# A written table of places for the attention's side units in place of a greedy schedule

## What was changed

The greedy placement and its weights are removed. A string gives, for each of the 160 steps, the letters of the units in slot 0 and slot 1 (a comma between them); each letter takes the next unit of its kind in the order of `wanted()`. The units themselves, their number, the steps, the lags and the buffers are as before.

```diff
-def weight_of(unit):
-
-    if unit[0] == "coarse":
-        return 0.3 + 1.1 * coarse_keys(unit) / HALF
-    return {"maxima": 0.4, "output": 2.0, "turn": 0.6, "router": 1.0}.get(unit[0], 1.2)
...
+KINDS = {"key": "k", "query": "q", "coarse": "c", "maxima": "m", "value": "v", "output": "o", "return": "o", "denominators": "d",
+         "norm": "n", "turn": "t", "router": "w"}
+PLACES = (
+    "qk, ,q , qk, q,c c,c v,cvc d,cmc q,c ,mdc cc, qc, c,ccd ,mc c,q ,mc "
+    "dc,c ,qc c,d m,c ccc,qc c,d m,c c,c c,c d,co cc, d, ,om c,c ,cc o, "
+    "c,c o, ccd, cko,c ,mc q,cc c,c , c, ,dccc c,q m,c ,cc ,c q,m c,c "
+    "ccd, c,q c,cc , mn,n cc, ,cc d, cc, ,ck c,qc c,q c, mc, cd, c,cvc "
+    "q,mc c,k c,c v, m, ,c dc, ,q , c,c ,c c,q m,c d, ,c co, "
+    "mk,c ,k v, c,dc ,oo q, qc,d o,mc cc,qv o,m dc, cq,cc d, cc,mcc ,cq cc,dc "
+    ",mc q, cc,d ,mc cc,cc d, mq,c cc,c cd,c oc,c q, d, m, c,c o, o,cc "
+    "o, c,o cd,t cc,t ,mc c,c ,c c, c,d ,cc , ,mc qc, c,c c,c ,q "
+    "cc, dmc, c,w c, ,cc c, ,dc c,q ,m c,c ,c ,c , c,d cc,c , "
+    ",mcc ,c c, ,cc ,c d, c, m, , , ,o ,d o, o, , ,"
+)
+
+
 def schedule():
-
 
 
     elsewhere = set(late_units()) | {("key", 0, 0), *(("query", h) for h in range(3)), *(("value", 0, i) for i in range(2)),
                                      *(unit for h in range(3) for unit in coarse_units(h) + [("maxima", h)])}
-    items = [item for item in wanted() if item[2] not in elsewhere]
-    at = [[[] for _ in range(PARTS)] for _ in range(STEP_COUNT)]
-    slots = [(s, part) for s in range(STEP_COUNT) for part in range(PARTS)]
-    spans = [HALF - first_query(s) * (not is_double(s)) for s, _ in slots]
-    ends = [0]
-    for span in spans:
-        ends.append(ends[-1] + span)
-    placed = {unit: -LOW_LAG - 1 for unit in elsewhere}
-    slot_of, credit = {unit: -MAXIMA_SLOTS for unit in elsewhere}, 0.0
-
-    def ready(due, earliest, unit, s, part):
-        if s < earliest:
-            return False
-        if unit[0] in ("key", "query"):
-            ropes = [step for other, step in placed.items() if other[0] in ("key", "query")]
-            if len(ropes) >= ROPES and s < ropes[-ROPES] + LOW_LAG - COS_LAG:
-                return False
-        if unit[0] == "coarse":
-            b, qc, gp, _ = PAIRS[unit[1]]
-            needs = [("query", unit[1]), ("key", 2 * b + (qc if unit[3] else 0), gp)]
-            if at[s][part] and at[s][part][-1][0] == "coarse":
-                return False
-            return all(n in placed and s >= placed[n] + HIGH_LAG + 1 for n in needs)
-        if unit[0] == "maxima":
-            return all(n in placed and PARTS * s + part >= slot_of[n] + MAXIMA_SLOTS for n in coarse_units(unit[1]))
-        if unit[0] == "router":
-            return all(("turn", 0, half) in placed and s > placed["turn", 0, half] + 2 for half in range(2))
-        if unit[0] == "output":
-            return unit[1] < 3 or all(("denominators", unit[1] * SPAN_PAIRS + 2 * unit[2] + k) in placed for k in range(2))
-        if unit[0] == "query" and PAIRS[unit[1]][0] or unit[0] in ("key", "value") and unit[1] >= 2:
-            return all(("norm", 1, half) in placed for half in range(2))
-        return True
-
-    for n, (s, part) in enumerate(slots):
-        rate, total = 0.0, 0.0
-        for due, _, unit in items:
-            total += weight_of(unit)
-            end = min(max((due + 1) * PARTS, n + 1), len(slots))
-            rate = max(rate, total / (ends[end] - ends[n]))
-        credit = min(credit, 1.0) + rate * spans[n]
-        while True:
-            item = next((item for item in items if ready(*item, s, part)), None)
-            if item is None or (credit < weight_of(item[2]) / 2 and s < item[0]):
-                break
-            credit -= weight_of(item[2])
-            placed[item[2]], slot_of[item[2]] = s, n
-            at[s][part].append(item[2])
-            items.remove(item)
-    assert not items, items
+    left = {letter: [] for letter in KINDS.values()}
+    for _, _, unit in wanted():
+        if unit not in elsewhere:
+            left[KINDS[unit[0]]].append(unit)
+    at = [[[left[letter].pop(0) for letter in part] for part in step.split(",")] for step in PLACES.split(" ")]
+    assert not any(left.values()) and len(at) == STEP_COUNT
     return at
```

## The program it belongs to

```python
def _attention(x, wq, wk, wv, wo, cos, sin, causal_bias):
    q = (x @ wq).reshape(b, s, NH, HD).transpose(0, 2, 1, 3)   # k, v alike, with NKV heads
    q = q * c + _rot_half(q) * sn                              # k alike
    scores = jnp.einsum('bhqd,bhkd->bhqk', q, k) / jnp.sqrt(jnp.asarray(HD, x.dtype))
    scores = scores + causal_bias
    attn = jax.nn.softmax(scores, axis=-1)
    out = jnp.einsum('bhqk,bhkd->bhqd', attn, v)
    return out @ wo
...
for l in range(L):
    x = jnp.clip(x + _attention(_rms(x, ln1_w[l]), ...), -100.0, 100.0)
    x = jnp.clip(x + _moe(_rms(x, ln2_w[l]), ...), -100.0, 100.0)
```

## The kernel as it stood

| | |
|---|---|
| median of 3 runs | 3437.09 us (3429.57 to 3439.58) |
| profiled execution, time / span | 3430.86 us / 3428.7 us |
| TensorE matmuls busy (share of the span) | 3020.1 us (88%) |
| VectorE | 2217.5 us (65%) |
| ScalarE | 1649.3 us (48%) |
| GpSimd | 1613.5 us (47%) |
| mean granted TensorE clock | 0.957 |

### Its profile

One profiled execution on the slowest core, in us unless ns is written; L12 is line 12 of the kernel. 1 busy time (PEld: TensorE's weight loads), 2 busy tenths in 40 slices (PEclk: granted clock), 3 DMA queues, 4 the chain that ended last, 5 costly groups with the idle time before them and its releaser, 6 DMA issues. The chain is left out here.

```text
span 3428.7 us, 53078 instructions
## 1 busy us (share of the span) xinstructions
PE 3020.1 (88%) x18216; PEld 1655.8 (48%) x18216; DVE 2217.5 (65%) x4574; ACT 1649.3 (48%) x2175; POOL 1613.5 (47%) x1618
## 2 busy tenths in 40 slices
PE   5777766989989998999988989899899899999998
PEld 2213223444445864444447744444458644444477
DVE  6436335785775557767775667858746578677654
ACT  3784873445545335455543344455443344554431
POOL 0000005667655227677652255776542276776521
PEclk9998987999999999999999999999999999999999
DMA  2000002001000111001000120010001200100011
GB/s 57 2 5 7 3 24 56 17 20 26 17 14 19 39 55 26 17 20 32 7 17 28 41 53 17 20 28 14 10 19 48 55 17 17 32 20 11 4 33 48
DMA packets 87080, 85.40 MB, mean 25 GB/s; under 512 B 17824, under 2 KB 64032, under 8 KB 86816
## 3 DMA queue, kind: packets, MB, share of 16 engines
q1 hardware_dynamic: 86816, 82.02, 9.3%
HBM read 36.35 MB, written 2.10 MB: 11 GB/s over the span
## 5 line engine op out<-in xcount | busy, mean ns | idle before, releaser
L1137 ACT ACTIVATE probs<-banks 128x1024 f32<-128x1024 f32 (+1 forms) x512 | 496.9, 971 | 497.8 <-PE banks L1238 475.3
L1057 POOL TENSOR_TENSOR prob_sum<-prob_sum,probs 128x512 f32<-128x512 f32 (+2 forms) x512 | 612.0, 1195 | 17.7 <-POOL prob_sum L1057 17.6
L923 DVE TENSOR_TENSOR prob_sum<-prob_sum,probs 128x512 f32<-128x512 f32 (+2 forms) x512 | 461.0, 900 | 142.0 <-PE banks L1258 70.3
L1258 PE MATMUL banks<-probs,values 128*64 128x512 f32 (+3 forms) x2560 | 507.7, 493 | 0.0
L563 DVE TENSOR_REDUCE earlier<-banks 128x1 f32<-128x512 f32 x512 | 328.2, 681 | 155.0 <-PE banks L765 154.9
L1064 POOL TENSOR_TENSOR mixed<-mixed,recip 128x512 f32<-128x512 f32 x128 | 167.4, 1308 | 484.0 <-ACT recip L661 484.0
L765 PE MATMUL banks<-k_hi,q_hi 64*128 64x512 f32 (+3 forms) x1536 | 319.5, 412 | 41.0 <-ACT q_hi L538 13.3
L565 DVE CUSTOM_DVE_ANT_0 unused<-banks,causal 128x128 f32<-128x128 f32 (+3 forms) x512 | 229.8, 486 | 192.1 <-PE banks L765 184.6
L1045 POOL TENSOR_SCALAR_AFFINE_SELECT probs<-probs 128x256 f32<-128x256 f32 x448 | 255.3, 583 | 152.3 <-ACT probs L1137 147.1
L1228 PE MATMUL banks<-q_hi,k_hi 64*128 64x512 f32 (+2 forms) x1536 | 289.1, 399 | 35.9 <-PEq L436 15.2
L522 POOL TENSOR_TENSOR swapped<-swapped,sin 128x512 f32<-128x512 f32 x160 | 221.0, 1381 | 209.0 <-DMA swapped<-raw 209.0
(11 more groups left out here) (186 smaller groups left out, 5058.2 us busy)
## 6 DMA issues: line engine op xcount, KB each, us to landing
swapped<-raw SPq DMA_DIRECT2D x640, 64.0 KB, 2.0
wgu<-in_wg_dram SPq DMA_DIRECT2D x64, 128.0 KB, 2.1
wgu<-in_wu_dram SPq DMA_DIRECT2D x64, 128.0 KB, 2.3
wd<-in_wd_dram SPq DMA_DIRECT2D x64, 128.0 KB, 2.3
shift<-maxrow SPq DMA_DIRECT2D x256, 2.0 KB
wq<-in_wq_pairs_dram SPq DMA_DIRECT2D x4, 512.0 KB, 3.6
wo<-in_wo_pairs_dram SPq DMA_DIRECT2D x4, 512.0 KB, 3.7
mixed<-in_x_dram SPq DMA_DIRECT2D x2, 512.0 KB, 5.1
```

The source lines that it names most:

```text
L923: dve.tensor_tensor(to, to, m.probs[s % PROBS][:, 0, column:column + HALF - q0], ALU.add).then_inc(m.s_add_v, 1)
L1057: pool.tensor_tensor(to, to, m.probs[s % PROBS][:, 1, column:column + HALF - q0], ALU.add).then_inc(m.s_add_p, 1)
L1137: act.activation(to[:, :, q0:HALF], scores[:, :].rearrange("p (k q) -> p k q", k=2)[:, :, q0:HALF], ACT.Exp, scale=1.0 / math.sqrt(HD)).th ...
L1258: mm = pe.matmul(heads[i * HD:(i + 1) * HD, q0:HALF], m.values[k_slot(kh)][:, (kt + x) % 4, g * HD:(g + 1) * HD], probs[:, i, column:colum ...
```

## On the chip

The edit saved 3.7% of the run time.

With the table the kernel takes 3309.26 us (median of 4 runs, 3303.55 to 3311.7) against 3438.34 us beside it: a ratio of 0.9625, 95% interval 0.9609 to 0.9641.

What follows compares the result with a forecast made beforehand. The prediction took TensorE to bound the attention stage, so that only its idle time could return: 3437 us, less 70 of waits at the transposition, plus 25 at bunched coarse products, about 3392 us, between 3345 and 3440.

Steps and rivals of the forecast that it cites:

- TensorE bounds the attention: Attention stage: TensorE busy 88, 97 and 94 of 100 us in three stretches, so unit order can return only its idle time.
- waits at the transposition of the maxima: Transposition of the maxima (L812): TensorE waits 106 us for VectorE's last reductions, the largest named part of its idle time.
- the distance: Transpositions two half steps behind their pair's last coarse product wait for VectorE; the table puts two thirds well over that minimum.
- 70 us of waits gone: Transposition of the maxima: two thirds of the 106 us of waits go, about 70 us, nearly all on the path.
- 25 us given back by bunched coarse products: Coarse products: 120 slots holding two or three wait for VectorE to release banks, about 0.2 us each, some 25 us.
- The other side: Bunched coarse products: each of 120 slots waits 1.0 us, 120 us in against 70 gone, about 3487 us; slower had 0.17.

## Review

### Why the prediction was wrong

The prediction was 3392 us, between 3345 and 3440: 70 us of TensorE's waits at one small product would go, and 25 us would be given back at others. Measured were 3309.26 us, against 3438.34.

**The main cause.** The table makes TensorE idle 87 us less over the four attentions (168.6 to 81.3), and its products 39 us faster, since half-speed time fell from 139 to 49 us; 126 of the 129 us are these two. Nearly all of the idle time that went, 86 us, stood at the transposition of the row maxima, for which VectorE must first reduce all coarse products ahead of it. VectorE takes its work in one fixed order; in the table's order it reaches the reductions that TensorE needs next in time. It has no less to do: it was busy 1547 us in the attentions before and 1559 after. This is a property of the places of all kinds of units together: with the projections' places alone the kernel was 1.14% faster, with those of the coarse products and transpositions alone 0.15%, of the denominators and outputs alone 0.44% slower, with projections and coarse products 2.52% faster, and with all 3.75%.

**Right: TensorE bounds the attention, and its waits at the transposition of the maxima were the largest thing to win.** They fell from 106.0 to 20.4 us.

**Wrong: the reason for these waits.** A step of the attention has two slots for such units, a half step each. The prediction took the distance, two half steps between the last coarse product of a pair of heads and the transposition of its maxima, as the cause, and sized the gain by the share of the pairs for which the table has more. The trace of before speaks against it: 28 of 29 pairs stood at two half steps, and ten of them had nearly all the waiting in the attentions, 94 of 96 us. In the table seven pairs still stand there, and six of these wait 0.0 us. With the transpositions alone moved back in the old order the waits stayed at 107.8 us and the kernel became 0.79% slower. With the transpositions of the table moved up to the old distance it was still 2.39% faster than before, and 45 of the 129 us were lost: distance is worth about a third, on top of the order. What goes with the order was read at two pairs, and there it is what VectorE has ahead of the reductions: the longest wait, 6.8 to 7.0 us in each layer, stood behind the router's picks (1733 to 1738.8 us in the second layer), and another of 1.96 us behind the subtraction of a query (1.18 us) that a projection five steps earlier had put there. The step that failed is the one from a wait's place to its cause: the question "what was VectorE doing meanwhile" was not asked. VectorE was busy in 92.5 of 95.5 us of these waits.

**Wrong size: 70 us of waits gone.** It was 86 us, 16 more. The prediction took two thirds of the waits for the two thirds of the pairs with more distance; pairs left at the old distance lost theirs as well.

**Wrong term: 25 us given back by bunched coarse products.** The prediction gave back 0.2 us in each of 120 slots that hold two or three coarse products at once and so would wait for VectorE to release their banks. All idle time of the attentions at other places than the transposition was 72.7 us before (168.6 - 95.9) and 71.3 us after (81.3 - 10.0): on balance nothing was given back. The fear was not empty, though. With the coarse products and transpositions moved alone, the transposition's waits fell by 70 us, but waits of TensorE at coarse products, scores and products with the values grew, and the kernel gained 0.15%. The table escapes this because its projections and denominators stand elsewhere too.

**Missing term: the clock, 39 us.** The prediction counted a wait by its length only. In the trace of before some of the waits are followed by products at half speed: four products with the values took 1.97 us behind the longest wait, at a granted clock of 0.50, and 1.08 us beside the same transposition in the kernel after. Half-speed time in which TensorE was busy fell from 119.7 to 45.5 us, and half of the difference is 37 us. Filling the waits of the kernel before with 104.7 us of useless products brought the half-speed time from 139 to 21 us and the kernel from 3439.9 to 3417.0 us; its own products took 50 us less. The Trainium skill, TensorE: Matmul & The Clock Gate, section HAM oscillation, takes the cost of slow time as half of it; by that rule the 90 us less of it would be an estimate of 45 us. The trace agrees roughly, with 39 us less busy time.

**The sum.** 45 us forecast, 16 more waits gone, 25 not given back and 39 for the clock make 125 of the 129 us. The largest miss in time is the clock, put at nothing without a reason; the wrong cause of the waits cost 16 us alone, since the two thirds that the prediction took from it came near by luck.

**The other side.** The prediction's way to a slower kernel, coarse products in bunches that wait for VectorE to free banks, is small in the whole table: waits of TensorE at coarse products for VectorE's last reductions were 8.5 us in 15 places, at most 1.0 us each.

**What stays open.** Which of the single projections matter, and why the denominators' places cost 0.44% alone and bring 1.2% once the rest stands (2.52 to 3.75%), was not settled; coarse products and denominators without the projections were not tried. That VectorE was held up by other work ahead of the reductions is shown at two pairs; over all pairs, half of the waiting time (48.9 of 95.5 us) passed with reductions themselves, and whether these came late or stood too close was not read pair by pair.

### What to carry to other kernels

When an engine waits for another that works in a fixed order, look at what that other engine did during the wait: if it was busy throughout, move work out from in front of the result that is wanted; moving the waiting instruction back alone may only put it behind the next result. Count a wait of TensorE with the slow products that can follow it, which were worth almost half of the idle time here (39 against 87 us). Places of units in an order fit one another: judge them together, since the parts of this table gave -1.14%, -0.15% and +0.44% alone and -3.75% together.

### What the runs showed of the hardware

VectorE's operations with two inputs in SBUF became several times longer while GpSimd added: the router's products and comparisons of 64 elements took 1.06 to 1.30 us beside GpSimd's additions of 1.26 and 1.73 us, and 0.22 us without; a subtraction of 512 elements took 1.18 us beside one and 0.69 us alone. They did not run slower throughout, they ended a fixed time behind GpSimd: in the trace of before, all 194 of VectorE's additions and subtractions of 512 elements that began while GpSimd had over 0.1 us left of a two-input operation ended 0.55 us after it, and all 19 of the picks of 64 elements with both inputs in SBUF 0.08 us after it. Four picks with an input in PSUM ended before GpSimd did. The Trainium skill, GPSIMD Engine Reference, section Specifications, says that GpSimd's SBUF interfaces are shared with VectorE and names instructions with two SBUF inputs as those that contend; the trace agrees, and shows a factor of five to six for the small ones.

A wait of TensorE can cost more than its length. With the waits filled, the granted clock of the attentions was 0.995, against 0.967 with them, and the kernel was 0.59% faster while TensorE did 104.7 us more work.
